# The first expert layer computes only the rows that each expert chose

## What was changed

The dense stage is replaced, in the first expert layer only. The search for the thresholds comes first. From the chosen flags a list of 512 row numbers is made for each expert, by matmuls with one-hot matrices. The normed rows with their 8 gates (544 bytes each) and a copy of the rows (the running sums) are written to DRAM. GpSimd's indirect transfers fetch 128 rows each, four for one expert; the expert computes one step of 512 rows; four indirect transfers that add in DRAM bring the weighted rows into the sums. An expert's adding transfers wait until those of the expert before have landed. At the end the sums are read back and layer norm begins. All eight experts' weights are split before the first fetch is issued. The second expert layer keeps the old function, without the code for the search; some semaphores are shared between stages with an offset.

```diff
-def expert_choice(nc, sb, sem, k, name, E, capacity, G, G_ready, gate, bank):
+def chosen_experts(nc, sb, sem, k, name, E, F, capacity, x, x_ready, acc, G, G_ready, w1_d, b1_d, w2_d, b2_d, index_d, bits_d,
+                   rows_d, sums_d, back, banks):
...
+    def sync(sp):
...
+        for c in range(NCH):
+            x_ready(sp, c)
+            ts = slice(4 * c, 4 * c + 4)
+            sp.dma_start(rows[:, ts, 0:D], x[:, ts, :]).then_inc(rows_out, 16)
+            sp.dma_start(sums[:, ts, :], x[:, ts, :]).then_inc(sums_out, 16)
+        sp.dma_start(b2[:, :], b2_d.rearrange("e d -> (e d)").unsqueeze(0)).then_inc(b2_loaded, 16)
+        sp.wait_ge(G_ready, 1)
+        sp.dma_start(rows[:, :, D:W], G[:, :, :]).then_inc(rows_out, 16)
+        for e in range(2, E):
+            sp.wait_ge(w_split, SPLITS * (e - 1))
+            load(e)
...
+        def split(e):
+            slot, done = e % 2, SPLITS * e
+            pool.wait_ge(w_loaded[slot], 32 * (e // 2 + 1))
+            for n, (w, wh) in enumerate(((w1, w1h), (w2, w2h))):
+                nc.gpsimd.tensor_scalar(w[:, slot, :], w[:, slot, :], WS, 1.0, ALU.mult, ALU.mult).then_inc(w_split, 1)
...
+                nc.gpsimd.tensor_tensor(wh[:, e, 1, :], w[:, slot, :], wh[:, e, 0, :], ALU.subtract).then_inc(w_split, 1)
...
+        def gather(e):
+            pool.wait_ge(slotd, e + 1)
+            for j in range(ST):
+                nc.gpsimd.indirect_dma_start(xg[:, e, j, :], None, rows_d[:, :],
+                                             bass.IndirectOffsetOnAxis(slots[:, ST * e + j:ST * e + j + 1], 0)).then_inc(gathered[e % 3], 16)
+        def scatter(e):
+            pool.wait_ge(weighed, e + 1)
+            after(pool, scattered, 16 * ST * e)
+            for j in range(ST):
+                nc.gpsimd.indirect_dma_start(sums_d[:, :], bass.IndirectOffsetOnAxis(slots[:, ST * e + j:ST * e + j + 1], 0),
+                                             yg[:, e, j, :], None, compute_op=ALU.add).then_inc(scattered, 16)
...
+        split(0)
+        pool.wait_ge(b2_loaded, 16)
...
+        for e in range(1, E):
+            split(e)
+        pool.wait_ge(rows_out, 16 * (NCH + 1))
+        gather(0)
+        gather(1)
+        pool.wait_ge(sums_out, 16 * NCH)
+        for e in range(E):
+            if e + 2 < E:
+                gather(e + 2)
+            scatter(e)
...
+        for n in range(STEPS + 1):
+            pe.wait_ge(partd, n + 1)
+            nc.tensor.matmul(cnt, ones[:, :], part[:, :], start=True, stop=True).then_inc(cntd, 1)
...
+        def listing(e):
+            pe.wait_ge(hotd, e + 1)
...
+            for t in range(NT):
+                last = nc.tensor.matmul(listed[e], hot_low[:, e % 2, t, :], hot_high[:, e, t, :],
+                                        start=(t == 0), stop=(t == NT - 1))
+            last.then_inc(listd, 1)
+        def turn(e):
+            pe.wait_ge(gathered[e % 3], 16 * ST * (e // 3 + 1))
+            after(pe, x_low, e)
+            for j in range(ST):
+                last = nc.tensor.transpose(R[:, 128 * j:128 * j + 128], xg[:, e, j, 0:D], k.ident[:, :])
+            last.then_inc(turned, 1)
+        def up_step(e):
+            pe.wait_ge(w_split, SPLITS * (e + 1))
+            pe.wait_ge(x_low, e + 1)
+            for f in range(FB):
+                after(pe, gelu_done, FB * (e - 1) + f + 1)
+                for wp, xp in PARTS:
+                    last = nc.tensor.matmul(U[f], w1h[:, e, wp, 128 * f:128 * f + 128], xgT[:, e % 2, xp, :],
+                                            start=(wp + xp == 0), stop=(wp == 1))
+                last.then_inc(up, 1)
+        def down_step(e):
+            pe.wait_ge(low_done, FB * (e + 1))
+            after(pe, weighed, e - 1)
+            for j in range(ST):
+                o = Y[e % 2][:, 128 * j:128 * j + 128]
+                nc.tensor.matmul(o, ones16[:, :], b2h[:, 128 * e:128 * e + 128], start=True, stop=False)
+                for f in range(FB):
+                    for hp, wp in PARTS:
+                        last = nc.tensor.matmul(o, hT[:, e % 2, hp, f, 128 * j:128 * j + 128],
+                                                w2h[:, e, wp, 128 * f:128 * f + 128], start=False, stop=(f == FB - 1 and hp == 1))
+            last.then_inc(down, 1)
+        pe.wait_ge(prepared, 5)
+        for e in range(3):
+            listing(e)
+        for e in range(E):
+            turn(e)
+            if e + 3 < E:
+                listing(e + 3)
+            up_step(e)
+            if e > 0:
+                down_step(e - 1)
+        down_step(E - 1)
...
+        act.wait_ge(scattered, 16 * ST * E)
+        for c in range(NCH):
+            ts = slice(4 * c, 4 * c + 4)
+            nc.scalar.dma_start(acc[:, ts, :], sums[:, ts, :]).then_inc(back[c], 16)
...
+        for n in range(STEPS):
+            kept = keep[:, n % 2, :, :]
+            thr = kept[:, 0, :]
+            link(nc.vector.tensor_tensor(cand[:, :, :].bitcast(I32), thr.bitcast(I32).unsqueeze(1).broadcast_to([128, CANDS, E]),
+                                         bits[:, n, :].unsqueeze(2).broadcast_to([128, CANDS, E]), ALU.bitwise_or))
+            link(nc.vector.tensor_tensor(ge3[:, :, :, :], G[:, :, :].unsqueeze(1).broadcast_to(by_cand),
+                                         cand[:, :, :].unsqueeze(2).broadcast_to(by_cand), ALU.is_ge))
+            nc.vector.reduce_sum(part[:, :].rearrange("p (c e) -> p c e", e=E),
+                                 ge3[:, :, :, :].rearrange("p c t e -> p c e t"), AX.X).then_inc(partd, 1)
+            dve.wait_ge(cntd, n + 1)
+            link(nc.vector.scalar_tensor_tensor(kept[:, 1:CANDS + 1, :].rearrange("p c e -> p (c e)"), cnt, capacity - 0.5,
+                                                cand[:, :, :].rearrange("p c e -> p (c e)"), ALU.is_gt, ALU.mult))
+            thr = keep[:, (n + 1) % 2, 0, :]
+            link(nc.vector.reduce_max(thr, kept.rearrange("p c e -> p e c"), AX.X))
+        link(nc.vector.tensor_tensor(eq[:, :, :], G[:, :, :], bc(thr), ALU.is_equal))
...
+        def one_hot(e):
+            after(dve, listd, e - 1)
+            nc.vector.tensor_tensor(hot_low[:, e % 2, :, :], lowf[:, :, e].unsqueeze(2).broadcast_to([128, NT, 128]),
+                                    lanes.unsqueeze(1).broadcast_to([128, NT, 128]), ALU.is_equal).then_inc(hotd, 1)
...
+        one_hot(0)
+        link(nc.vector.tensor_copy(highf[:, :, :], place[:, :, :]))
+        for e in range(E):
+            made = nc.vector.tensor_tensor(hot_high[:, e, :, :], highf[:, :, e].unsqueeze(2).broadcast_to([128, NT, ST]),
+                                           fours.unsqueeze(1).broadcast_to([128, NT, ST]), ALU.is_equal)
+        link(made)
+        for e in range(E):
+            made = nc.vector.tensor_tensor(hot_high[:, e, :, :], hot_high[:, e, :, :],
+                                           token[:, :, e].unsqueeze(2).broadcast_to([128, NT, ST]), ALU.mult)
+        made.then_inc(highd, 1)
+        for e in range(3):
+            one_hot(e) if e > 0 else None
+            take_list(e)
+        def x_lower(e):
+            dve.wait_ge(x_up, e + 1)
+            nc.vector.tensor_tensor(xgT[:, e % 2, 1, :], R, xgT[:, e % 2, 0, :], ALU.subtract).then_inc(x_low, 1)
+        def lower(e, f):
+            dve.wait_ge(upper_done, FB * e + f + 1)
+            nc.vector.tensor_tensor(hT[:, e % 2, 1, f, :], h32[:, f, :], hT[:, e % 2, 0, f, :], ALU.subtract).then_inc(low_done, 1)
+        def weigh(e):
+            dve.wait_ge(down, e + 1)
+            for j in range(ST):
+                last = nc.vector.tensor_scalar(yg[:, e, j, :], Y[e % 2][:, 128 * j:128 * j + 128], xg[:, e, j, D + e:D + e + 1],
+                                               1.0 / WS, ALU.mult, ALU.mult)
+            last.then_inc(weighed, 1)
+        x_lower(0)
+        for e in range(E):
+            if e + 3 < E:
+                one_hot(e + 3)
+            lower(e, 0)
+            if e + 3 < E:
+                take_list(e + 3)
+            for f in range(1, FB):
+                lower(e, f)
+            if e + 1 < E:
+                x_lower(e + 1)
+            if e > 0:
+                weigh(e - 1)
+        weigh(E - 1)
...
+        rows = nc.dram_tensor("m0_rows", (N, D + 8), FP32, kind="Internal").ap()
+        sums = nc.dram_tensor("m0_sums", (N, D), FP32, kind="Internal").ap()
+        m0 = chosen_experts(nc, sb, sem, k, "m0", 8, 512, max(4, -(-N * 2 // 8)), x, ln0.x_ready, acc, r0.G, r0.G_ready,
+                            *stacked("L0_ffn_"), a["c_index"], a["c_bits"], rows, sums, x_loaded, banks)
+        ln1 = layer_norm(nc, sb, sem, k, "ln1", acc, m0.acc_ready, x, xT, banks[0:2])
+        stages += [r0, m0, ln1]
```

More of the change, by code:

```diff
@@ L726, in expert_choice @@
     gt = sb.big(name + "_gt", [128, NT, E], FP32)
     eq = sb.big(name + "_eq", [128, NT, E], BF16)
[L728 to L735, removed]
+    ch = sb.big(name + "_chosen", [128, NT, E], BF16)
@@ new lines, in chosen_experts @@
```

(242 more changed lines are left out.)

190 lines of the change are left out of this document (100 added, 90 removed).

## The computation

```python
def _L0_ffn_ref(x, Wr, W1, b1, W2, b2):      # x (2, 1024, 128), E = 8, hidden width 512
    N = B * S                                  # 2048
    k = max(4, ceil(N * 2.0 / E))              # 512
    xt = x.reshape(N, D)
    scores = jax.nn.softmax(xt @ Wr, axis=-1)
    G, idx = jax.lax.top_k(scores.T, k)
    X_in = xt[idx]
    h = jax.nn.gelu(jnp.einsum('ekd,edh->ekh', X_in, W1) + b1[:, None, :], approximate=False)
    X_e = jnp.einsum('ekh,ehd->ekd', h, W2) + b2[:, None, :]
    contrib = (G[..., None] * X_e).reshape(E * k, D)
    return jnp.zeros((N, D)).at[idx.reshape(-1)].add(contrib).reshape(B, S, D)
...
x = _layernorm(x + _L0_attn_ref(...))
x = _layernorm(x + _L0_ffn_ref(x, ...))
x = _layernorm(x + _L1_attn_ref(x, ...))
```

## The kernel as it stood

| | value |
|---|---|
| time, median of 3 (lowest to highest) | 1169.68 us (1169.36 to 1170.66) |
| the profiled execution: its time, its span | 1171.6 us, 1169.8 us |
| granted TensorE clock, mean over the span | 0.888 of full speed |
| PE, DVE, ACT, POOL busy | 957.5, 847.2, 730.7, 388.8 us |
| DMA | 15.95 MB, mean 14 GB/s |

### Its profile

How to read it: one execution, slowest core, us unless ns; L and a number is a source line. 1 busy time by engine, 2 the same in 40 slices (tenths; PEclk the granted TensorE clock), 3 DMA queues, 4 the chain that set the end, 5 groups by cost and what they waited for, 6 DMA issues and landing times. The chain is left out here.

```text
span 1169.8 us, 25198 instructions
## 1 busy us (share of the span) xinstructions
PE 957.5 (82%) x8718; PEld 702.1 (60%) x8718; DVE 847.2 (72%) x1992; ACT 730.7 (62%) x1348; POOL 388.8 (33%) x433
## 2 busy tenths in 40 slices
PE   4999999999999778999997623789844447999994
PEld 3678877887788645666775422623333435676773
DVE  5677777777777467888997588544456767898886
ACT  3566656665666475877996421688643255788885
POOL 3444434443444091222321141100052371343442
PEclk9899999999999968999999655689966758999998
DMA  5000000000000000000200000000000000000001
GB/s 189 2 1 2 0 0 0 0 0 0 0 0 1 1 19 18 19 20 19 77 0 1 0 1 0 1 2 2 1 0 1 1 10 11 29 18 27 27 9 36
DMA packets 22244, 15.95 MB, mean 14 GB/s; under 512 B 2769, under 2 KB 20513, under 8 KB 22178
## 3 DMA queue, kind: packets, MB, share of 16 engines
q1 hardware_dynamic: 22178, 15.09, 4.3%
HBM read 14.03 MB, written 1.05 MB: 13 GB/s over the span
## 5 line engine op out<-in xcount | busy, mean ns | idle before, releaser
L1148 DVE TENSOR_TENSOR area<-area 128x512 f16<-128x512 f32 x256 | 183.3, 760 | 44.3 <-ACT area L1105 40.9
L1099 ACT ACTIVATE area<-psum,m_b1T 128x512 f32<-128x512 f32 x256 | 170.3, 686 | 44.4 <-DVE area L1148 20.5
L1041 PE MATMUL psum<-area 128*128 128x128 f16 x3072 | 196.4, 221 | 1.1 <-DVE acc L1162 1.1
L1041 PEld LDWEIGHTS psum<-area 128*128 128x128 f16 x3072 | 186.0, 99 | 17.8 <-issue 1.3
L1024 PE MATMUL psum<-area 128*128 128x512 f16 x768 | 190.9, 394 | 5.1 <-POOL area L980 5.1
L484 ACT ACTIVATE area<-psum,a_nmax 128x128 f32<-128x128 f32 (+2 forms) x192 | 105.0, 582 | 111.5 <-DVE a_nmax L555 97.3
L400 PE MATMUL psum<-area 128*128 128x129 f32 x1152 | 157.4, 282 | 3.2 <-DVE acc L566 1.8
L600 POOL TENSOR_TENSOR area<-area 128x512 f32<-128x512 f32 x64 | 81.2, 1269 | 213.7 <-DVE area L548 213.6
L1105 ACT ACTIVATE area<-area 128x512 f16<-128x512 f32 x256 | 149.6, 624 | 0.0
L555 DVE TENSOR_REDUCE a_nmax<-psum 128x1 f32<-128x128 f32 (+7 forms) x128 | 97.0, 758 | 69.5 <-PE psum L375 67.6
L400 PEld LDWEIGHTS psum<-area 128*128 128x128 f32 x1152 | 138.6, 192 | 13.3 <-issue 3.9
(11 more groups left out here) (283 smaller groups left out, 1517.0 us busy)
## 6 DMA issues: line engine op xcount, KB each, us to landing
m_w<-L_ffn_W_in SPq DMA_DIRECT2D x16, 256.0 KB, 3.0
m_w<-L_ffn_W_in SPq DMA_DIRECT2D x32, 128.0 KB, 2.1
x<-L_attn_x_in SPq DMA_DIRECT2D x4, 256.0 KB, 4.9
out<-x SPq DMA_DIRECT2D x4, 256.0 KB, 2.3
area<-L_attn_w_aq_in SPq DMA_DIRECT2D x1, 512.0 KB, 5.9
area<-L_attn_w_ak_in SPq DMA_DIRECT2D x1, 512.0 KB, 6.7
area<-c_cos_in SPq DMA_DIRECT2D x1, 512.0 KB, 7.5
area<-c_sin_in SPq DMA_DIRECT2D x1, 512.0 KB, 8.0
```

The lines of the kernel that those rows point to most:

```text
L1041: last = nc.tensor.matmul(Y[l % 2][:, 128 * j:128 * j + 128], hT[:, l % 4, hp, f, 128 * j:128 * j + 128], w2h[:, slot, wp, 128 * f:128 * f ...
L1099: nc.scalar.activation(h32[:, n % 4, :], U[n % 4], ACT.Gelu, scale=1.0 / WS, bias=b1T[:, bass.ds(2 * FB * turn + FB * (l // 4) + f, 1)]).t ...
L1148: nc.vector.tensor_tensor(hT[:, l % 4, 1, f, :], h32[:, n % 4, :], hT[:, l % 4, 0, f, :], ALU.subtract).then_inc(low_done, 1)
```

## Timing with the edit

The kernel now needs 1.3% more time.

The changed kernel takes 1184.76 us (median of four, 1184.17 to 1187.22) against 1170.16 us before (1169.36 to 1170.66): a ratio of 1.0129, with a 95% interval from 1.0112 to 1.0147. It is slower by 14.6 us.

A forecast was written before the change was run, and what follows sets the result against it. TensorE bounds the old stage; the new one runs serially: first list 483 us, rows 490, eight experts at 11 us to 578, ending 22 us to 600 against 637, so 37 us less: 1133 us, range 1108 to 1168.

The forecast's parts named there:

- the part that runs before the experts: Start of the first expert stage: fifteen probes of about 2.8 us end at 468 us, flags, ranks and first list at 483 us.
- The weight split: On GpSimd beside the search: scaling 1.6 us, about 65 us in all from 414 us, ready at 480 us, no later than the list.
- the first rows: After the first list: the first fetched rows were put at 490 us.
- 11 us an expert: Expert rounds: TensorE 8 to 13 us by clock, GpSimd's transfers 10 us; 11 us taken, 88 us for all, to 578 us.
- the 600 us forecast: Stage end: last down matmuls, last adding transfers and read-back add about 22 us, to 600 us, where 637 us stood before.
- the transfers: GpSimd in the expert rounds: eight indirect transfers an expert, guessed at 1.3 us each, 10 us.
- The way to slower that was named: GpSimd held 2.5 us or more per indirect transfer: 64 take 160 us, layer norm near 655 us, kernel 1188 us; slower 0.15.
- TensorE's clock: Expert matmuls: TensorE idles at first, clock uncertain; 8 us an expert at full speed, 13 us at the low level.

## Afterwards

### Why the prediction was wrong

The forecast was 1133 us, 37 us faster; the kernel takes 1184.8 us, 14.6 us slower than before (ratio 1.0129, interval 1.0112 to 1.0147). Layer norm begins at 648.1 us, where the forecast had 600 us and the kernel before 637.2 us.

**The main cause** is the order of two steps in VectorE's queue. The weighting of one expert's result stands behind the subtraction for the rows of the expert two further on. Those rows are fetched by GpSimd only after it has issued the adding transfers of the expert before. (A fetch is an indirect transfer that brings an expert's chosen rows in; an adding transfer brings its weighted result into the sums. Each expert has four of both.) So adding transfers, fetches, landing, transposing, copying, subtracting and weighting follow each other in a ring of 18 to 20 us for each expert, while the matmuls' result lies ready for 9 us (expert 3's from 569.57 to 578.73 us). With those two steps exchanged and nothing else, the kernel took 1158.3 us (ratio to the kernel before 0.9892, interval 0.9876 to 0.9909), and layer norm began at 621.8 instead of 648.1 us: 26.3 us were due to that order.

**Right: the part that runs before the experts.** Fifteen serial probes, flags and the first list were put at 483 us, from durations of the dense kernel; the first fetch was issued at 484.2 us. In part this is luck: the probes ended at 471.2 us, 3 us behind the forecast, and flags and list took 12 us where 15 us were put. The weight split, put at 480 us, ended at 468 us and cost nothing. Its term was mis-sized, since its scaling took 0.62 us and not the 1.6 us read from the dense kernel (the last section has the row).

**Nearly right: the first rows.** They were expected at 490 us and landed at 493.4 us, because the first two fetches held GpSimd 2.4 and 2.5 us, not 0.95 (the last section tells why).

**The step that failed: 11 us an expert.** The forecast took 11 us from two engines' work, TensorE's 8 to 13 us and GpSimd's 10 us, as though the two ran beside each other and nothing waited in between. From the first expert's adding transfers to the sixth's a round took 19.1 us. That is 8.1 us over the forecast in each of five rounds, 41 us, of the 48 us by which layer norm came later than the 600 us forecast; 3.4 us are the first rows', and some 4 us are not assigned to a term. TensorE itself, busy 74.3 us in 164 us or 9.3 us an expert, lay within its 8 to 13 us. The forecast did not follow the order in which each engine's queue takes its steps: work on two engines overlaps only if no step waits for a later expert's step.

**A term that was too small: the transfers.** A fetch holds GpSimd 0.95 us and an adding transfer 1.56 us, each with 0.30 us behind it, so eight take 12.4 us, against 10 us from the guess of 1.3 us each. This became the limit in a kernel with the two steps exchanged that also gives experts 3 to 7 copies of earlier lists, and so leaves out five one-hot compares of 2.3 us on VectorE and has another output: 13.0 us a round, and 1147.0 us in one run. So even this kernel, with less work than the real one, does not reach 1133 us.

**The way to slower that was named** had a price of 2.5 us or more for each transfer. The kernel came out slower, close to the 1188 us given there, but that is a coincidence and not this mechanism: the mean price is 1.55 us, or 1.74 us with the issues that VectorE delayed counted in (92.0 us busy over 64, and 0.30 us each).

**TensorE's clock** was named as the uncertain term, and did fall, to 0.67 in the experts' window where the middle of the dense stage had 0.96 to 1.00. It decided little: with the steps exchanged it rose only to 0.70, TensorE's busy time went from 74.3 to 72.5 us, and 26 us came off.

**After the stage**, 2.6 us more were lost between layer norm's start (10.8 us later than before) and the end of the span (13.4 us later). About half of it lies in a later stage, the tree attention, where the first 40 us that answer to each other (757 to 797 us before, 768 to 808 us after) were granted a clock of 0.87 before and 0.84 after. No run isolates that.

### What to carry to other kernels

A stage that is cut from 32 steps to 8 loses what hid its waits: sum it by rounds, from one step's event to the same event of the next, through every queue it passes, and not by the busiest engine. In an engine's queue put the step that releases a slow transfer before the step that waits for one. Price an indirect transfer by how long it holds the engine that issues it as well as by its landing; with 64 of them in 164 us the first is what counts.

### What the hardware showed that was not expected

**An indirect transfer waits for a VectorE operation that is already running.** The timeline of the changed kernel, with a one-hot compare L1015 (float32 inputs in SBUF, 2048 elements in each partition) under way when the adding transfer L841 is issued:

```profile
520.39 2.28 DVE L1015 TENSOR_TENSOR area<-area,m_index 128x2048 f16<-128x2048 f32 x1
520.75 3.42 POOL L841 DMA_INDIRECT m_sums<-area,m_slots  x1 [17.98 <-DVE area L1047]
...
524.48 1.58 POOL L841 DMA_INDIRECT m_sums<-area,m_slots  x1 [0.30 <-issue]
```

The issue ends 1.50 us after the compare does (522.67 to 524.17 us), and an issue with nothing beside it, as the next one, takes 1.58 us: as though it had not begun before. When the VectorE operation starts behind the issue instead, nothing is lost. Both cases stand beside each other at 584 us, with the shorter subtraction L1042:

```profile
583.95 1.56 POOL L841 DMA_INDIRECT m_sums<-area,m_slots  x1 [0.30 <-issue]
...
584.03 0.69 DVE L1042 TENSOR_TENSOR area<-area 128x512 f16<-128x512 f32 x1 [0.42 <-ACT area L947]
...
585.12 1.29 DVE L1042 TENSOR_TENSOR area<-area 128x512 f16<-128x512 f32 x2 [0.41 <-ACT area L947]
...
585.81 2.05 POOL L841 DMA_INDIRECT m_sums<-area,m_slots  x1 [0.30 <-issue]
```

The issue at 583.95 us takes its usual 1.56 us though a subtraction starts 0.08 us later; the one at 585.81 us finds two subtractions running until 586.41 us and takes 2.05 us. In a kernel with the compares left out for experts 3 to 7 each expert's first adding transfer took 1.55 to 1.63 us; with them the first three took 3.42 us.

Every VectorE operation that holds an issue up in these traces has both inputs in SBUF. The subtraction L1038 is of the same kind and size as L1042 and takes as long, but one of its inputs is in PSUM, where the results of matmuls stand, and it holds nothing up. In the kernel with the two steps exchanged:

```profile
591.22 0.69 DVE L1038 TENSOR_TENSOR area<-psum,area 128x512 f16<-128x512 f32 x1 [1.97 <-ACT area L952]
591.46 1.57 POOL L841 DMA_INDIRECT m_sums<-area,m_slots  x1 [0.30 <-issue]
```

The issue finds L1038 running for another 0.45 us and takes its usual 1.57 us. Two other issues that find L1038 running for another 0.36 and 0.32 us take 1.62 us each, as an expert's first adding transfer does with nothing beside it. No run was made for this alone.

The Trainium skill, SBUF — State Buffer, "Who interferes with whom", says that a VectorE operation of the tensor_tensor kind has no 2-port mode, but that with both inputs in SBUF it contends with what GpSimd reads from SBUF. The trace fits this, if an indirect transfer counts as such a reader: it takes its row numbers from the list m_slots. The same section of the Trainium skill infers that making descriptors is not held up by such an operation; for indirect transfers the trace differs, 3.42 us against 1.56. What the issue waits for inside is not shown.

**An adding transfer is dearer than a fetch, twice.** It holds GpSimd 1.56 us against 0.95 us, and lands 3.3 us after its issue against 2.5 us, though it moves 512 bytes a row against 544. Whether the adding or the direction does it was not tried. The wait for the expert before to have landed costs nothing while fetches fill it, but shows at the end: the last three experts' first adding transfers are 9.6 to 10.4 us apart, of which four issues are 7.4. By the Trainium skill, DMA: Bandwidth & Descriptors, "Rules for kernel authors", that wait is needed: an accumulating transfer reads its destination and writes it later, and another write that lands in between is lost. No run here left the wait out.

**GpSimd's scaling of the weights took 0.62 us where the dense kernel's took 1.61 us**, for the same 128x512 float32 values. The first of sixteen that take 0.62 us each:

```profile
413.89 0.62 POOL L821 TENSOR_SCALAR m_w<-m_w 128x512 f32<-128x512 f32 x1
```

The new line multiplies by 64 and then by 1.0, the old one by 64 alone. Another GpSimd product with one factor alone, 2048 values in each partition in the dense kernel, took 5.36 us, 2.6 ns a value, against 1.2 ns here. No run exchanged the two forms in one place, so it is likely, and not shown, that the form is the cause.
